# Turning mirrored heads by a reversed write of PSUM instead of a product with a mirror matrix

## The edit

Three places change. In a mirrored norm stage the eight products with the mirror are dropped, and ScalarE makes the mirrored copy by reading the same turned banks backwards. In both head stages the output of heads 2 and 3 of a group is turned by a transpose whose destination in PSUM has a step of minus one.

```diff
+def reversed_tokens(v, count):
+    return bass.AP(v.tensor, v.offset + count - 1, [v.ap[0], [-1, count]])
...
                     if mirrored:
-                        act.wait_ge(mirror_turned, g + 1)
                         for k in range(KD):
                             scale = 1.0 if weight is None else weight[:, k:k + 1]
-                            nc.scalar.activation(c.hT_mirrored[:, k, :], c.psum[:, KD + k, 0:step_tiles * P], ACT.Copy,
-                                                 scale=scale)
+                            nc.scalar.activation(c.hT_mirrored[:, k, :], reversed_tokens(c.psum[:, k, :], step_tiles * P),
+                                                 ACT.Copy, scale=scale)
...
                     last.then_inc(turned, 1)
-                    if mirrored:
-                        for k in range(KD):
-                            for j in range(step_tiles):
-                                at = (step_tiles - 1 - j) * P
-                                last = nc.tensor.matmul(c.psum[:, KD + k, at:at + P], normed[:, j, k * P:(k + 1) * P],
-                                                        c.mirror, start=True, stop=True)
-                        last.then_inc(mirror_turned, 1)
...
                             unit = half * HG + i
-                            if i < HG // 2:
-                                last = nc.tensor.transpose(bank_of(unit, 1), o[:, unit, :], c.ident)
-                            else:
-                                last = nc.tensor.matmul(bank_of(unit, 1), o[:, unit, :], c.mirror, start=True, stop=True)
+                            to = bank_of(unit, 1)
+                            last = nc.tensor.transpose(to if i < HG // 2 else reversed_tokens(to, P), o[:, unit, :], c.ident)
...
-                        turned = bank_of(i, turned_bank(half))
-                        if i < 2:
-                            last = nc.tensor.transpose(turned, o[:, half * HG + i, :], c.ident)
-                        else:
-                            last = nc.tensor.matmul(turned, o[:, half * HG + i, :], c.mirror, start=True, stop=True)
+                        to = bank_of(i, turned_bank(half))
+                        last = nc.tensor.transpose(to if i < HG // 2 else reversed_tokens(to, P),
+                                                   o[:, half * HG + i, :], c.ident)
```

More of the change, by code:

```diff
@@ L251, in norm_stage @@
         turned = c.sem(name + "_turned")
-        mirror_turned = c.sem(name + "_mirror_turned")
         stored = c.sem(name + "_stored")
```

## The computation

```python
x = L0_attn_x                                             # 8 x 256 x 256
x = layernorm(x + L0_attn(x, ...))   # gated delta rule, 16 heads of 128, gated MLP
x = layernorm(x + L0_ffn(x, ...))    # int8 weights, 256 -> 1024 -> 256
x = layernorm(x + L1_attn(x, ...))   # two-pass slot attention, 16 heads, 128 slots
x = layernorm(x + L1_ffn(x, ...))    # mixture of experts, top 4 of 16, 2 shared

# end of L0_attn, o is tokens x (heads * 128):
o = rmsnorm(o, o_norm_w) * silu(gate)
x = x + o.reshape(B, T, H * DV) @ wo
```

## The kernel as it stood

| what | value |
|---|---|
| time, median of 3 runs | 744.0 us (738.2 to 754.58) |
| span of the profiled execution (slowest core; all: 721.5 to 732.4) | 732.4 us |
| TensorE products, busy | 607.3 us (83%), 3518 instructions |
| VectorE busy | 430.6 us (59%) |
| ScalarE busy | 358.5 us (49%) |
| mean granted TensorE clock, slowest core | 0.904 |
| mirror products, line 356 (norm stages) | 16 |
| mirror products, line 936 and line 2286 (head stages) | 32 and 32 |

### Profiler output for the unedited kernel

One profiled execution on the slowest core, in us unless ns is written; L12 is line 12 of the kernel. 1 busy time (PEld: TensorE's weight loads), 2 busy tenths in 40 slices (PEclk: granted clock), 3 DMA queues, 4 the chain that ended last, 5 costly groups with the idle time before them and its releaser, 6 DMA issues. The chain is left out here.

```text
span 732.4 us, 9755 instructions; the slowest of 8 cores (721.5 to 732.4 us)
## 1 busy us (share of the span) xinstructions
PE 607.3 (83%) x3518; PEld 534.5 (73%) x3518; DVE 430.6 (59%) x995; ACT 358.5 (49%) x905; POOL 75.4 (10%) x86
## 2 busy tenths in 40 slices
PE   5578998898978974967958898899789887875997
PEld 4458897887867973856847887788778786774876
DVE  2386647747746332122286697979797968573331
ACT  2374784685493353131265446646564755442410
POOL 0112022013004002000000400130012001200000
PEclk9799999999998797989887896999699978987999
DMA  7830300300000000700258111031001000102200
GB/s 170 260 102 1 101 1 30 102 0 30 2 1 30 1 1 1 212 1 0 36 115 238 22 44 36 1 102 58 16 0 44 2 1 7 37 1 75 90 1 14
DMA packets 40235, 36.33 MB, mean 50 GB/s; under 512 B 15305, under 2 KB 30492, under 8 KB 40188
## 3 DMA queue, kind: packets, MB, share of 16 engines
q1 hardware_dynamic: 40188, 35.72, 17.8%
HBM read 35.45 MB, written 0.26 MB: 49 GB/s over the span
## 5 line engine op out<-in xcount | busy, mean ns | idle before, releaser
L2578 DVE SCALAR_TENSOR_TENSOR s_act_in<-psum,s_conv_all,s_act_in 128x255 f32<-128x255 f32 (+2 forms) x192 | 79.2, 477 | 10.7 <-ACT s_act_in L2374 10.3
L1168 DVE SCALAR_TENSOR_TENSOR d_qkv<-d_pre,d_conv_all,d_qkv 128x256 f32<-128x256 f32 x144 | 62.2, 494 | 18.0 <-ACT d_qkv L1027 17.4
L2210 PE MATMUL psum<-s_sq,s_lefts 128*128 128x128 f32 x224 | 43.8, 356 | 14.8 <-DVE s_sq L2689 14.6
L2210 PEld LDWEIGHTS psum<-s_sq,s_lefts 128*128 128x128 f32 x224 | 38.9, 252 | 18.6 <-issue 13.5
L1212 DVE COPY_PREDICATED d_X<-square_mats,psum 128x256 f32<-128x256 uint32 x40 | 19.6, 500 | 27.8 <-PE psum L884 21.1
L2143 PE MATMUL psum<-s_pairs_level,s_uj 128*128 128x128 f32 x224 | 31.4, 281 | 4.6 <-DVE psum L2639 2.4
L2399 ACT ACTIVATE s_uj<-psum 128x512 f32<-128x512 f32 x28 | 16.8, 600 | 34.8 <-PE psum L2111 34.4
L2143 PEld LDWEIGHTS psum<-s_pairs_level,s_uj 128*128 128x128 f32 x224 | 28.4, 194 | 6.5 <-ACT s_uj L2399 3.3
L2374 ACT ACTIVATE s_act_in<-psum,s_conv_all 128x256 f32<-128x256 f32 x64 | 25.0, 483 | 15.5 <-PE psum L2094 15.5
L1057 ACT ACTIVATE d_y<-psum 128x256 f32<-128x256 f32 x48 | 18.0, 382 | 28.9 <-PE psum L861 25.6
L2824 POOL TENSOR_TENSOR s_own_pairs<-s_pairs,square_mats 128x1024 f32<-128x1024 f32 x4 | 9.7, 2432 | 210.0 <-DVE s_left_end L2620 210.0
(11 more groups left out here) (372 smaller groups left out, 1521.6 us busy)
## 6 DMA issues: line engine op xcount, KB each, us to landing
ahead<-L_ffn_routed_w SPq DMA_DIRECT2D x2, 1408.0 KB, 12.7
h_w_in<-L_attn_wq SPq DMA_DIRECT2D x4, 512.0 KB, 4.2
h_w_in<-L_attn_wk SPq DMA_DIRECT2D x4, 512.0 KB, 6.2
h_w_in<-L_attn_wv SPq DMA_DIRECT2D x4, 512.0 KB, 7.2
h_w_o<-L_attn_wo SPq DMA_DIRECT2D x4, 512.0 KB, 3.5
h_w_in<-L_attn_Wk SPq DMA_DIRECT2D x4, 512.0 KB, 5.0
h_w_in<-L_attn_Ww SPq DMA_DIRECT2D x4, 512.0 KB, 5.5
h_w_in<-L_attn_Wq SPq DMA_DIRECT2D x4, 512.0 KB, 3.7
```

The lines of the kernel that those rows point to most:

```text
L1168: nc.vector.scalar_tensor_tensor(to, pre[:, w, h, at:at + T], conv_all[:, w, tap, m * HG + h:m * HG + h + 1], to, ALU.mult, ALU.add).then_ ...
L2210: last = nc.tensor.matmul(bank_of(r, 5 - l % 2), lefts[:, l, r, :], right_pair(aT[:, half * HG, :], r % 2 * P, BANK_KIND, l), start=True, ...
L2578: nc.vector.scalar_tensor_tensor(to, x, conv_all[:, min(w, V), m * HG + h, tap:tap + 1], to, ALU.mult, ALU.add).then_inc(conv_step, 1)
```

## Measured

The edit cost 1.8% of the run time.

The changed kernel took 745.55 us (median of 4 runs, 745.2 to 747.78) and the kernel before 741.1 us (735.97 to 754.58, 4 runs). The ratio that goes with them is 1.018, interval 1.012 to 1.024. Timed again beside each other, on one chip, it was 1.012, interval 0.995 to 1.029, with medians of 752.46 us after (6 runs) and 754.5 us before (11 runs). The first interval lies above 1, the second holds 1. So no gain is shown, and no loss that comes back when it is timed again.

A forecast was written before the change was run, and what follows sets the result against it. ScalarE's wait and copies were taken to bound the mirrored norm stages, and a chain alternating between engines the head stages. Gains of 1.9 and 0.2 us, about 2 of 744 us, gave 742 us, between 735 and 749 us.

The forecast's parts named there:

- its gain of 2 us: Whole kernel: 1.9 us from norm stages plus 0.2 us from head stages, about 2 us of 744, or 0.3%.
- What bounds the place: Mirrored norm stages: nothing overlaps, ScalarE's copies close them; head stages: turning is a short step in a chain alternating between engines.
- A term of 1.9 us from the norm stages: First and fourth norm stages: ScalarE's idle 0.87 + 1.05 us leaves the path, reversed reads costing what forward ones do.
- a smaller rival: Stage after a norm stage: TensorE, eight products fewer, stays longer at the lower clock, costing a microsecond or two; no chance given.
- A term of 0.2 us from the heads: Head stages: 64 mirror products become transposes, eight taking 1.04 us against 1.06 us, gaining about 8 x 0.02 us.
- The rival of a slow step of minus one: PSUM writes or ScalarE reads slow; transposes at three times 0.13 us add 17 us: 759 us; slower by over 2%: 0.05.
- The range of 735 to 749 us: Whole kernel: range around the forecast of 742 us; within 2% given 0.92, faster by over 2% 0.03.

## Review

### Why the prediction was right in part and wrong in its sum

The main cause of the measured outcome: the time of the kernel is that of its slowest core, and the slowest core was almost always one of a pair that ran at a low granted clock, 0.81 from 60 to 180 us of the profiled execution. In 42 of 43 executions of the five kernels the core that ended last had a mean clock under 0.90. In the changed kernel such cores took 744.4 us on average (734.7 to 768.5) and the others 726.4 us. The pairs were low in 24 of 44 cases in the kernel before and in 21 of 40 in the changed one, so nothing shows that the change brings them. The prediction had no term for this: it set the 16 us by which the runs of the kernel before differ beside its gain of 2 us, and did not ask whether the median could come out on the other side for that reason alone. All four first executions of the changed kernel had at least one (745.2 to 747.78 us); of the kernel before two of the four lay at 736 and 738 us. That the first ratio came out as 1.018 fits this, though the cores of those first runs of the kernel before were not listed; timed again on one chip it was 1.012 (0.995 to 1.029), an interval that holds 1. The low clock was shown; which condition of the chip sets it off was not tried.

On undisturbed cores, those of a pair whose granted clock was 0.90 or more on both, the change is worth -0.4 us (-1.2 to 0.6) and not the 2 us forecast. Two effects cancel, a loss by the norm stages and a gain by the heads, and that they do so almost to nothing is luck. Step by step:

- **What bounds the place.** The prediction said that ScalarE's wait ends the mirrored norm stages. That held in the fourth: from the first turn to the next block it took 3.4 us before and 2.5 us after. It failed in the first, where SyncE's last load is issued after ScalarE is done (10.14 against 9.60 us on one core of the changed kernel, and so on all eight), and 4.47 us became 4.26 us in one profiled execution and stayed 4.47 in the other. That the turn of the output is a short link between two steps of VectorE held in the first head stage.
- **A term of 1.9 us from the norm stages.** ScalarE's idle time of 0.87 and 1.05 us did vanish, the reversed reads cost nearly what the forward ones did, and yet the time went up. This is the step that failed. The norm stages alone cost 2.1 us (0.8 to 3.8) rather than gaining 1.9. Beside the 0.87 us that the first stage does not give, the prediction put at nothing what the dropped mirror products, 1.9 us of TensorE's work in each stage, do for its clock just ahead of a stage in which it is the bound. Without them the first 10 us after the fourth norm stage ran at 1.2 GHz (granted clock 0.50) on four of ten undisturbed cores, and the stretch up to the first decay product took 27.5 to 27.6 us there in place of 23.8 to 23.9. With the products put back and read by nobody the undisturbed cores came down from 726.4 to 724.2 us. The prediction named this as a smaller rival, at a microsecond or two, and left it out of the sum; it was of that size (2.2 us), and so large enough to take the whole gain of 1.9 us. In the profiled execution with the norm stages changed alone the pieces are -0.4 us in the first stage, -1.0 in the fourth and +2.2 behind it, together +0.8 us, the low end of the measured 0.8 to 3.8.
- **A term of 0.2 us from the heads.** Mis-sized: with the heads changed alone the undisturbed cores gained 1.8 us (0.7 to 2.9). One fault was the count: the prediction read eight records of float32 products in 1.06 us as eight products and the 64 records of mirror turns as 64 products. A float32 product is two records, so they were four products and 32 turns, and a turn by product takes 0.27 us where a transpose takes 0.13. That the turns got cheaper shows as VectorE's wait in the first head stage, 10.8 us before and 8.7 us after on one core, 8 waits each. In the second head stage VectorE waited for the turn only 1.0 us in all before, in one place, so there was next to nothing to gain. How much of the 1.8 us the cheaper turns are stays open: in the one profiled execution of that kernel the undisturbed cores spent as long in the first head stage as before, and gained 1.7 us after the fourth norm stage, where the instructions are the same and the clock was higher (21.9 us to the first decay product in place of 23.6).
- **The rival of a slow step of minus one** (759 us) did not come: of 32 transposes in the first head stage, half of them reversed, 26 took 272 or 273 ns, like the forward ones before.
- **The range of 735 to 749 us** held the first median, 745.55 us, by luck, as that median was set by the low pairs. It did not hold those of the second comparison, 752.46 us after and 754.5 us before. It came from runs of the kernel before alone, without asking what spread them: in the changed kernel the clocks of the cores divide into two levels, 18 us apart.

One reservation: the clock at the start of that later stage also depends on the moment. The kernel before and the kernel with the heads changed alone run the same instructions there, and the first had about 0.80 in its first 10 us on seven of eight undisturbed cores, the second 1.00 on four of four. So the averages over executions carry the verdict on the norm stages, and the rows show where the time goes; what decides the clock there beyond the dropped products was not tried.

### What to carry to other kernels

Look at the granted clock and span of every core before a difference of a per cent is believed; where pairs of cores fall to a lower clock, compare the cores that did not. Before an engine's wait is counted as a gain, see whether another engine, also one that only issues loads, ends the block after it. Work of TensorE that looks superfluous, just ahead of a stage that TensorE bounds, may be what keeps its clock up: price its removal with the rows of the stage that follows. And count records by instruction in the source first: in float32 a turn by a product is two records and by a transpose one, which shortens the wait of the engine that needs the turn, if it has one.

### What was not expected of the hardware

- A third level of the granted clock, 0.81 (0.8125 in the clock records), beside 0.50 and 1.00, for a stretch that ends while the load goes on (core 0 of the changed kernel is back at 0.96 from 180 to 220 us). The Trainium skill, "TensorE: Matmul & The Clock Gate", section on the clock gate (Part 1), describes a peak-current limiter that takes a whole die to 13/16 of the clock once three of its cores run dense matmuls, and holds it while the load lasts. The level agrees (13/16 is 0.8125). The extent does not: here pairs of cores fell together, and among the 86 dies of 43 executions there were 45 with one low pair and one that was not, and 25 with both low. In the first profiled execution of the changed kernel cores 0 and 1 hold 156 us of it each, and cores 2 and 3 of the same die none.
- A step of minus one costs next to nothing here in both uses: transposes that write PSUM backwards (272 to 273 ns, as forward) and copies of ScalarE that read it backwards (478 against 470 ns and 400 against 382 ns for one).
- Adding products whose results are dropped made the undisturbed cores of the changed kernel 2.2 us faster (1.2 to 3.0).
